# One load for both halves of a chunk's rows in the first edge stage of a four-layer graph network

### Which function is being tuned?

```python
h = jnp.maximum(_layernorm(x, axis=-1), 0.0)
x = x + _L1_gnn_ref(h, edge_index, W_edge, b_edge, W1, b1, W2, b2, eps)
# _L1_gnn_ref
m = relu(concatenate([h[src], h[dst]], axis=1) @ W_edge + b_edge)
neigh = segment_sum(m, dst, num_segments=n_nodes)
rst = (1.0 + eps[0]) * h + neigh
out = relu(rst @ W1 + b1) @ W2 + b2
```

### What does the change do?

A chunk's rows are loaded by one transfer of whole rows in place of two of half rows. The 4 rows of a partition lie together in XH, so a piece is 4 KB long instead of 512 B. The load is issued in the step of the former first load, and waits for what the second waited for: that the slot's stream half has been added (`x_done`). The add waits on the same landing as the transposes.

```diff
                 def load(c, u):
-                    after(sp, T_ps, c - R + 1)
-                    sp.dma_start(xh[:, u, :, 0:D], rows(XH, c)[:, :, 0:D]).then_inc(hl[u], 16)
-
-                def load2(c, u):
                     after(sp, x_done, c - R + 1)
-                    sp.dma_start(xh[:, u, :, D:2 * D], rows(XH, c)[:, :, D:2 * D]).then_inc(xl[u], 16)
+                    sp.dma_start(xh[:, u], rows(XH, c)).then_inc(hl[u], 16)
...
-                each_pair(sp, [(0, load, n), (2, load2, n), (3, keep, steps), (6, store, n), (7, store2, n)])
+                each_pair(sp, [(0, load, n), (3, keep, steps), (6, store, n), (7, store2, n)])
...
                 def finish(c, u):
                     dve.wait_ge(B_ps, c + 1)
-                    landed(dve, xl, c, u)
+                    landed(dve, hl, c, u)
```

More of the change, by code:

```diff
@@ L1580, in edge_messages @@
                                 "chain", "zeroed", "carried", "taken"))
-        hl, xl, hs, os = ([st.sem(f"{v}{i}") for i in range(R)] for v in ("hl", "xl", "hs", "os"))
+        hl, hs, os = ([st.sem(f"{v}{i}") for i in range(R)] for v in ("hl", "hs", "os"))
         doubled = st.sem("doubled")
```

### What does the profiler show before the change?

The page is one execution under the profiler, slowest core; times in us unless marked ns, Lnnn a source line. Parts: engine busy times, 40 slices in busy tenths (PEclk is TensorE's granted clock), DMA queues, the critical chain, the costliest instruction groups (busy, mean ns, idle before and its releaser), DMA issues. The chain is left out here.

```text
span 5583.9 us, 89887 instructions
## 1 busy us (share of the span) xinstructions
PE 3607.1 (65%) x16972; PEld 2264.6 (41%) x16972; DVE 3910.5 (70%) x15140; ACT 2967.4 (53%) x8824; POOL 2891.5 (52%) x2795
## 2 busy tenths in 40 slices
PE   6687533999997869999966577766300005347674
PEld 5523201999995434444444455444200001114342
DVE  7799765999997981222266577778578877848763
ACT  8825301555554545455477555555366655559752
POOL 0027676666664553222100467647777745367467
PEclk9999855999999999999999899988755555569987
DMA  8802111000004863333389888876322224232122
GB/s 283 274 21 49 40 50 40 31 30 31 30 31 122 198 158 91 90 92 92 94 304 312 264 272 281 285 229 190 124 77 75 75 70 137 91 117 68 46 83 67
DMA packets 511240, 700.18 MB, mean 125 GB/s; under 512 B 127093, under 2 KB 286325, under 8 KB 511065
## 3 DMA queue, kind: packets, MB, share of 16 engines
q1 hardware_dynamic: 420120, 552.71, 31.8%
q0 software_dynamic: 90944, 145.77, 9.3%
HBM read 385.67 MB, written 326.86 MB: 128 GB/s over the span
## 5 line engine op out<-in xcount | busy, mean ns | idle before, releaser
L1412 POOL DMA_INDIRECT edge_from_rows<-normed_stream,edge_twice x196 | 207.9, 1061 | 487.6 <-DVE edge_twice L1687 377.3
L1381 ACT ACTIVATE mlp_g<-mlp_psG,mlp_b 128x512 f32<-128x512 f32 x392 | 269.3, 687 | 332.0 <-PE mlp_psG L1357 331.6
L1396 DVE SCALAR_TENSOR_TENSOR mlp_u<-mlp_psU,mlp_b,mlp_t 128x512 f32<-128x512 f32 x98 | 73.5, 750 | 531.1 <-PE mlp_psU L1363 531.1
L1412 POOL DMA_INDIRECT mlp_attr_rows<-in_edge_attr,dst_edge x196 | 195.2, 996 | 458.0 <-DMA attr_sorted<-mlp_attr_rows 418.9
L1028 POOL DMA_INDIRECT attend_hs<-normed,attend_gidx x196 | 279.2, 1425 | 215.2 <-ACT attend_gidx L1110 182.1
L1176 PE MATMUL attend_psM<-ident,attend_prod 128*128 128x128 f32 x3136 | 382.3, 275 | 0.8 <-DVE attend_prod L1098 0.8
L1176 PEld LDWEIGHTS attend_psM<-ident,attend_prod 128*128 128x128 f32 x3136 | 375.1, 192 | 3.6 <-DVE attend_prod L1098 1.4
L2511 PE MATMUL fold_psF<-dst_through,ones 128*128 128x1 f32 x2 | 0.6, 347 | 571.0 <-PEq L140 571.0
L1357 PE MATMUL mlp_psG<-mlp_t,mlp_w 128*128 128x512 f32 x784 | 354.1, 594 | 12.8 <-ACT mlp_t L1375 12.8
L1363 PE MATMUL mlp_psU<-mlp_g,mlp_w 128*128 128x512 f32 x784 | 352.3, 592 | 0.0
L1419 POOL DMA_INDIRECT out<-fold_y,dst_last x196 | 194.1, 991 | 224.6 <-ACT fold_y L2479 174.4
(11 more groups left out here) (586 smaller groups left out, 12518.0 us busy)
## 6 DMA issues: line engine op xcount, KB each, us to landing
normed_stream<-norm_xh SPq DMA_DIRECT2D x98, 512.0 KB, 3.0
edge_xh<-normed_stream SPq DMA_DIRECT2D x196, 256.0 KB
norm_xin<-in_x SPq DMA_DIRECT2D x194, 256.0 KB, 3.4
normed<-norm_h SPq DMA_DIRECT2D x98, 256.0 KB, 3.2
attended<-norm_y SPq DMA_DIRECT2D x98, 256.0 KB, 3.3
moments_y<-attended SPq DMA_DIRECT2D x98, 256.0 KB
mlp_out<-moments_turned SPq DMA_DIRECT2D x98, 256.0 KB
mlp_y<-mlp_out SPq DMA_DIRECT2D x98, 256.0 KB
```

The lines of the kernel that those rows point to most:

```text
L1381: nc.scalar.activation(g[:, u % 2, m, :], psG[m][:], ACT.Gelu, bias=b1[:, m:m + 1]).then_inc(G_sb, 1)
L1396: nc.vector.scalar_tensor_tensor(u_sb[:, u, :], psU[u % 2][:], b2[:], t[:, u, :], ALU.add, ALU.add).then_inc(U_sb, 1)
L1412: pool.indirect_dma_start(out=dst, out_offset=None, in_=table, in_offset=bass.IndirectOffsetOnAxis(ap=idx, axis=0), bounds_check=bound, oo ...
```

### How fast was the old version?

| | us |
|---|---|
| median of 3 runs (5584.15 to 5598.61) | 5590.42 |
| the profiled execution | 5585.61 |
| its span | 5583.9 |
| VectorE busy in the span | 3910.5 (70%) |
| TensorE matmuls busy | 3607.1 (65%) |
| ScalarE busy | 2967.4 (53%) |
| GpSimd busy | 2891.5 (52%) |

### What was expected?

The prediction took the first edge stage as bound by transfers, with the gathers last to land. It summed 7 us of packet time and 13 us of gaps to about 20 us saved, expecting 5570 us, between 5530 and 5640.

### What happened to the run time?

Run time went up by 2.4%.

| | before | after |
|---|---|---|
| median of 4 runs each, us | 5589.27 | 5721.33 |
| profiled span, us | 5583.9 | 5719.5 |
| first load issued to last sum with the stream, us | 3123.8 to 3730.0 | 3118.0 to 3862.8 |

The change makes the kernel slower: the ratio is 1.0238, 95% interval 1.0225 to 1.025, or 132 us. The stage that it touches grew from 606.2 to 744.8 us, by 138.6 us, so that the whole loss lies there.

A forecast was written before the change was run, and what follows sets the result against it.

The forecast's parts named there:

- Transfers bound the stage, the gathers land last: First edge stage, about 610 us: read as bound by DMA transfers, with PE waiting 113.5 us for gathered rows.
- the DMA engines' 88%: First edge stage: the two DMA kinds together keep the 16 engines 63.6% + 24.2% = 88% busy.
- for nothing that the profile shows: GpSimd's 109.7 us idle ahead of one kind of gather, nearly all of it with no wait shown in the profile.
- The stores queue behind the load: First edge stage: the load waits for the vector sum of four chunks earlier, with the stores behind it; no size given.
- the 4.4 us of that sum: Estimated time from that vector sum through load, transposes and matmuls to the sum two chunks on, without the landing.
- its 3.0 us: Landing time of a 512 KB transfer, taken from the stage before; with 4.4 us it should hide inside two 6.1 us steps.
- The slower case that was named: Load landing takes 9 us beside the gathers: 0.6 us a step over 98 steps, 5645 us; slower had chance 0.28.
- Fewer packets save 7 us of packet time: First edge stage loads: 90,112 packets become 11,264, so packet time falls by 108 engine-us, 7 us of the span.
- A third of 37 us for the gaps behind packets: Idle 12% of DMA engines as gaps after packets: 78,848 fewer give up to 37 us; a third, 13 us, was taken.
- The range, 5530 to 5640 us: Predicted interval for the whole kernel's time, around the expected 5570 us.
- the chance of 0.28 for slower: Whole kernel: chance 0.28 for slower, beside 0.42 for faster and 0.30 for within 0.3%.

### Why was the prediction wrong?

The main cause: the merged load waits for the vector sum of the chunk four before it, and it carries this wait to the head of SyncE's step, ahead of the store that frees the gather buffers. In the kernel before, that store left 2.33 us after TensorE began to transpose the gathered rows; in the changed one 10.52 us after. GpSimd has two buffers, so its first gather into a freed buffer (a refill) came later, a turn of a buffer took 30.27 us in place of 24.28, and TensorE waited for the rows. With that store alone issued one step sooner the changed kernel took 5576.44 us, and with the same wait alone put ahead of that store the kernel before took 5706.5 us.

- **"Transfers bound the stage, the gathers land last": half wrong, and the first step that failed.** That TensorE waits for gathers was read rightly. That the DMA engines' 88% was the reason was not. GpSimd's own work set most of the pace: in the kernel before, 587.7 us passed from its first gather of the stage to its last, and of these 508.3 us are 391 intervals at a regular 1.30 us, 53.0 us late refills, and 26.4 us slower intervals inside a chunk. The regular interval was 1.30 us as well in the changed kernel, with the DMA engines busy 69% of the time. GpSimd's idle time "for nothing that the profile shows" was, beyond the regular 0.30 us ahead of each gather, a wait on the landing of the store that frees a buffer: 109.7 us less 193 x 0.30 is 51.8 us, against the 53.0 us of late refills. It rose to 256.7 us with the change and fell to 95.3 us with that store alone moved. The Trainium skill, "Perfetto Trace Analysis", section "Optimization Strategy", says that a gap that repeats on the engine that should be saturated can mean too few buffers. GpSimd's trace has such gaps: 29 refills came over 2 us late after the change and 11 before. No run here changed the number of buffers.
- **"The stores queue behind the load": seen, and put at nothing. This step made the sign wrong.** The prediction named it in half a sentence and then asked only whether the load would land in time. It did: TensorE's transposes waited 0.2 us for it, though the 4.4 us of that sum has no row behind it and its 3.0 us was the landing of a store. The step from the store of the gathered rows to the buffers that it frees was not taken. It holds the loss of 132 us: 118 us came with the wait alone, and all of it went when that store was issued a step sooner, 0.54 us after the transposes. The slower case that was named, a landing of 9 us that stalls the transposes, did not happen, and its 5645 us lay 76 us under the result.
- **"Fewer packets save 7 us of packet time": no such gain shows.** In the changed kernel, store late, the hardware queue took 52.6% of 660 us x 16 for 114.59 MB with 4 KB loads, 48.5 ns per 1000 B. With the same load cut into 512 B pieces it took 51.5% of 670 us x 16 for 117.02 MB, 47.2 ns. With the store one step sooner it was 46.5 ns with 4 KB loads and 46.9 ns with 512 B loads, about 3 us of the stage in favour of the long pieces, in a pair in which the kernel with short ones was the faster. The Trainium skill, "DMA: Bandwidth & Descriptors", section "Specifications", puts the smallest transfer for full rate at 512 B; these numbers agree.
- **"A third of 37 us for the gaps behind packets": wrong.** With the store in time the engines were idle 11.6% of the time (100 - 63.8 - 24.6) with 60,171 packets and 10.0% (100 - 66.4 - 23.6) with 145,767. The idle share does not go with the number of packets. The same two kernels took 5576.44 us with long pieces and 5561.06 us with short ones.
- **The range, 5530 to 5640 us, and the chance of 0.28 for slower** followed from pricing one consequence of a later wait in place of all transfers behind it. The range did not even reach the 5645 us of its own slower case.

### What carries over to other kernels?

A wait in an in-order queue holds all that stands behind it. Before a wait is moved up, list the transfers behind it in the step, and ask of each whose buffer it frees and how many of those there are. An engine that issues gathers and stands idle at regular intervals, with a busy DMA beside it, is to be checked against its own time for the gathers (here 508 of 588 us) and against the landing that frees its buffer before the time is put down to bandwidth. Merging transfers that already have 512 B pieces gained no time here.

### What was not expected of the hardware?

Loads in pieces of 512 B cost the DMA engines about the same per byte as pieces of 4 KB: 47.2 and 48.5 ns per 1000 B of the whole hardware queue in two kernels that are otherwise equal, with the store late, and 46.9 and 46.5 ns in two with the store in time. In the last two the short pieces even went with 15 us less (5561.06 against 5576.44 us). There the first gathers into a freed buffer were late by 21.7 us in all in place of 38.4, and those that were late came 5.7 us after the store (median) in place of 7.9; why stays open.
